# Cross attention beside a recurrence: a third bank for scores, a second for turns, a bank of its own for turned-back heads, and a new order

## The chip, the cores and the metric

One core of one Trainium2 chip. The metric is the device time of one execution in microseconds (us). The kernel before takes 1768.76 us, the median of three runs (1767.61 to 1770.76).

## What is computed

Two pre-norm decoder layers over `x` of 4 sequences, 512 tokens, 128 features; 16 heads of 8 features. Layer 0 is self-attention, cross attention to a context of 77 tokens, and a mixture of eight experts. Layer 1 starts with a linear recurrence over all 512 tokens in the place of self-attention, then cross attention to the same 77 tokens, then a second mixture of experts. Cut to what matters here:

```python
def step(S, ins):                       # layer 1, one token of the recurrence, per sequence and head
    r_t, w_t, k_t, v_t, a_t, b_t = ins
    Sa = jnp.einsum('bhvk,bhk->bhv', S, a_t)
    S = S * jnp.exp(w_t)[:, :, None, :] + Sa[..., None] * b_t[:, :, None, :] + v_t[..., None] * k_t[:, :, None, :]
    return (S, jnp.einsum('bhvk,bhk->bhv', S, r_t))
...
q = _rope((query @ wq.T + bq))          # layer 1, cross attention
k = _rope((key @ wk.T + bk))
scores = jnp.einsum('bqhd,bkhd->bhqk', q, k) / np.sqrt(D) + mask
attn = jax.nn.softmax(scores, axis=-1)
out = jnp.einsum('bhqk,bkhd->bqhd', attn, v) @ wo.T + bo
...
x = x + _L1_attn_ref(_layernorm(x), ...)
x = x + _L1_xattn_ref(_layernorm(x), ctx_1024, ctx_1024, ...)
x = x + _L1_ffn_ref(_layernorm(x), ...)
```

## The kernel before

**Chunks.** From the first mixture of experts on, the work goes in four chunks of 128 tokens of each sequence. A chunk's tokens are the 128 partitions. The recurrence must go through its chunks one after the other, so the kernel runs other work of later and earlier chunks beside it: in the steps of chunks 0 to 2 the experts of chunks 1 to 3, and in the end of chunk 2 and all of chunk 3 the cross attention of chunks 0, 1 and 2. The cross attention of chunk 3 and the last mixture of experts (`pe_ffn1` and its partners) come behind the recurrence.

**The recurrence** lives on VectorE (DVE). `dve_steps(dve, c, t0, t1)` issues the steps t0 to t1 of chunk c, two tokens in four instructions (L1051, L1054, L1056, L1059), each waiting for the one before. GpSimd (POOL) prepares blocks of 16 steps (`pool_pairs_a`, `pool_pairs_b`) and multiplies out the results; DVE adds `dve_dots` (L1013) and `dve_outputs` (L1096) once a block. A chunk's sequences go through memory: SyncE's queue (`sp_rec`) writes `dense` to `scr_seq` and reads it back as `seqs`, after `dve_rec_units` (L910, L915) has made the last two. A finished chunk goes through memory once more (`sp_out1`), is normalised and projected (`pe_out1` in three parts, "mean", "var", "wo"; `dve_out1_center`, `dve_out1_norm`, `dve_out1_residual`).

**Cross attention of layer 1**, signals `z`. Setup once: `pe_ctx1`, `act_ctx1`, `dve_ctx1`, `sp_ctx1` (context turned, keys and values projected, masks, keys copied into strips). For a chunk c: norm (`dve_norm_stats`, `dve_norm_apply`), turned (`pe_turn1`, `act_turn1`), projected (`pe_query1`), rotary tables applied (`dve_query1`) and copied by SyncE's queue into `q1_s` (`sp_query1`). Then for each sequence b, called a block here:

- `pe_scores1`: four groups of four matmuls, one bank a group; `dve_masked1` adds the mask to each group and then takes the maxima and their negatives;
- `act_exp1`: 16 exponentials on ScalarE (ACT);
- `pe_probs1`: four groups of four transposes into a bank; `act_probs1` copies each group out;
- `pe_weigh1`: 16 matmuls with the values; `act_heads1` copies the result out;
- `pe_back1`: four transposes; `dve_finish1` divides by the sums;
- after four blocks `pe_project1`, `act_project1`, `dve_residual1`.

The accumulator has eight banks. Before, cross attention uses four:

```python
score_bank = up_bank                    # two banks for scores
turn_bank, head_bank = y_bank           # one for every turn, one for the heads
...
pe.wait_ge(z.masked, n - 1)             # pe_scores1: group n takes the bank of group n - 2
...
pe.wait_ge(z.pT, 4 * n + g)             # pe_probs1: a group waits for ACT's copy of the one before
...
pe.wait_ge(z.hd, n)                     # pe_weigh1: waits for dve_finish1 of the block before
```

Every engine runs its instructions strictly in the order in which the program lists them, at the end of the kernel, by hand: on TensorE (PE) scores(0), scores(1), then for each block probs, weigh, scores of block + 2, back; on ACT probs, the exponentials of the next block, heads; on DVE the steps of the recurrence with `dve_masked1`, `dve_finish1` and the others written in between at fixed steps. In the text, masked(1,2) is `dve_masked1` of chunk 1, block 2, and so on; "at step 84" means ahead of it.

## Time and profile before

| what | value |
|---|---|
| median of three runs | 1768.76 us (1767.61 to 1770.76) |
| profiled execution: its own time | 1764.37 us |
| its span from first to last instruction | 1762.6 us |
| mean granted TensorE clock | 0.758 of full speed |
| busy: PE, DVE, ACT, POOL | 78%, 61%, 36%, 25% of the span |

The shares are averages over stages that have different limits: PE is over 90% busy in the first 700 us, DVE in most of 800 to 1200 us, and neither from 1200 us on. The sections below go by the stretch that the change touches, from 1124 us to 1583 us of the span. Times "at 1202.8" are us from the span's start. A wait is given as the trace gives it: the idle time of an engine ahead of an instruction and what ended it.

### The profile page before, as it was taken

The numbers are of one execution on the slowest core, as the hardware profiler recorded it, in microseconds if no ns is written. First come the engines' busy times: TensorE is split into PE (matmuls) and PEld (weight loads), VectorE is DVE, ScalarE is ACT, GpSimd is POOL, SyncE is SP. The second block draws the span as 40 slices with busy tenths as digits, with TensorE's granted clock in tenths as the row PEclk, the third lists the DMA queues.
The fourth block names the chain that finished last, engine by engine and source line by source line (L and its number), as shares of the span: only waits on it lengthen the run. The fifth ranks groups of instructions, "written<-read, shape, count | busy, mean of one in ns | idle before, by whom it ended". The sixth has DMA issues, their size and how long they took to land.

```text
span 1762.6 us, 23025 instructions
## 1 busy us (share of the span) xinstructions
PE 1366.0 (78%) x7876; PEld 743.1 (42%) x7876; DVE 1079.1 (61%) x3048; ACT 633.3 (36%) x1329; POOL 445.9 (25%) x854
## 2 busy tenths in 40 slices
PE   5999999999999979962286459345667774778887
PEld 2444444444444336642054237115456552553332
DVE  5666666555555312439989979997767644315554
ACT  0455555555555533420132122112414241332222
POOL 2223220000000000016546545563514311002222
PEclk7899999999989979986688669555555555555555
DMA  3000000000000101250241051140100000000000
GB/s 90 14 14 15 2 16 15 1 15 1 15 1 1 49 13 60 72 126 12 66 96 48 24 114 49 53 84 6 53 7 0 7 13 0 7 1 1 1 0 25
DMA packets 63284, 52.35 MB, mean 30 GB/s; under 512 B 6256, under 2 KB 51088, under 8 KB 63008
## 3 DMA queue, kind: packets, MB, share of 16 engines
q1 hardware_dynamic: 54856, 35.80, 8.8%
q10 hardware_dynamic: 8312, 15.09, 2.8%
q8 instruction: 63, 1.03, 0.2%
q14 instruction: 53, 0.43, 0.1%
HBM read 36.65 MB, written 8.39 MB: 26 GB/s over the span
## 4 chain that ended last, share of the span: by engine, by line
PE 28%; DVE 25%; issue 4%; ACT 4%; DMA 1%; POOL 1%; SPq 1%; ACTq 0%; POOLq 0%; DVEq 0%
DVE terms L1051 4%; DVE terms L1056 4%; PE st_bank L1313 4%; DVE hist L1059 3%; PE st_bank L1476 3%; DVE sums L1054 3%; PE st_bank L1296 2%; PE pv_bank L1296 2%; PE st_bank L775 2%; ACT p_T L1393 2%; PE st_bank L765 1%; DVE x_sb L831 1%; PE st_bank L1327 1%; PE pv_bank L765 1%; PE st_bank L1447 1%
## 5 line engine op out<-in xcount | busy, mean ns | idle before, releaser
L465 PE MATMUL st_bank<-q_t,k_t 32*128 32x512 f32 (+4 forms) x1152 | 351.2, 569 | 7.0 <-ACT probs L633 5.8
L633 ACT ACTIVATE probs<-st_bank 128x512 f32<-128x512 f32 (+3 forms) x576 | 273.3, 527 | 221.1 <-PE st_bank L465 217.8
L465 PEld LDWEIGHTS st_bank<-q_t,k_t 32*128 32x128 f32 (+1 forms) x1152 | 120.5, 181 | 181.5 <-ACT probs L633 122.1
L445 PE MATMUL smax_bank<-k_t,q_t 32*128 32x512 f32 (+3 forms) x490 | 180.4, 572 | 6.6 <-DMA k_t<-qk_f 5.9
L658 POOL TENSOR_SCALAR sdev<-meanvar 128x4 f32<-128x4 f32 x24 | 5.7, 238 | 569.5 <-DVE meanvar L535 569.5
L445 PE MATMUL mix_bank<-k_t,q_t 32*128 32x512 f32 (+3 forms) x270 | 141.2, 604 | 0.2 <-DVE turn_a L557 0.2
L485 PE MATMUL pv_bank<-probs,v_aug 128*32 128x512 f32 (+4 forms) x1152 | 134.3, 538 | 2.6 <-ACT heads_T L645 1.8
L445 PE MATMUL st_bank<-k_t,q_t 32*128 32x512 f32 (+3 forms) x264 | 134.8, 591 | 0.0
L775 PEld LDWEIGHTS st_bank<-down,hidden 128*128 128x128 f32 x1024 | 121.3, 195 | 27.7 <-DVE x_sb L831 16.1
L775 PE MATMUL st_bank<-down,hidden 128*128 128x128 f32 x1024 | 121.8, 278 | 13.7 <-DVE x_sb L831 13.7
L575 DVE TENSOR_REDUCE mx<-smax_bank 128x1 f32<-128x512 f32 x127 | 84.1, 686 | 47.5 <-PE smax_bank L445 23.8
L1051 DVE TENSOR_TENSOR terms<-hist,by_state 128x96 f32<-128x96 f32 x255 | 107.1, 420 | 6.7 <-DVE hist L1059 0.5
L1313 PE MATMUL st_bank<-ident,p 128*77 128x128 f32 x256 | 70.4, 429 | 45.6 <-ACT p_T L1393 45.6
L1059 DVE TENSOR_REDUCE hist<-terms 128x32 f32<-128x128 f32 x256 | 95.5, 373 | 8.8
L1056 DVE TENSOR_TENSOR terms<-sums,rows_kb 128x64 f32<-128x64 f32 x256 | 87.4, 341 | 8.8
L683 POOL TENSOR_SCALAR_AFFINE_SELECT probs<-probs 128x256 f32<-128x256 f32 x128 | 52.7, 412 | 157.9 <-ACT probs L633 157.9
L1385 ACT ACTIVATE p<-p,neg 128x77 f32<-128x77 f32 x256 | 65.5, 346 | 63.5 <-DVE neg L1364 63.5
L855 ACT ACTIVATE hidden<-st_bank 128x512 f32<-128x512 f32 x64 | 38.2, 597 | 132.4 <-PE st_bank L765 132.4
L1393 ACT ACTIVATE p_T<-st_bank 77x512 f32<-77x512 f32 x64 | 37.9, 593 | 126.0 <-PE st_bank L1313 126.0
L1296 PE MATMUL st_bank<-k_s,q_s 32*128 32x77 f32 x256 | 63.5, 422 | 24.8 <-DMA q_s<-turn_a 15.0
L765 PE MATMUL st_bank<-x_T,up 128*128 128x512 f32 x128 | 74.1, 662 | 6.0 <-ACT hidden L855 5.9
L1313 PEld LDWEIGHTS st_bank<-ident,p 128*77 128x77 f32 x256 | 50.2, 242 | 64.0 <-issue 63.4
(341 smaller groups left out, 2753.7 us busy)
## 6 DMA issues: line engine op xcount, KB each, us to landing
seqs<-scr_seq SPq DMA_DIRECT2D x40, 256.0 KB, 7.2
up<-in_up ACTq DMA_DIRECT2D x28, 256.0 KB, 2.9
down<-in_down ACTq DMA_DIRECT2D x28, 256.0 KB, 3.3
scr_seq<-dense SPq DMA_DIRECT2D x24, 256.0 KB, 2.3
q_t<-qk_f SPq DMA_DIRECT2D x32, 64.0 KB, 2.1
k_t<-qk_f SPq DMA_DIRECT2D x16, 73.6 KB, 2.2
x_sb<-in_x SPq DMA_DIRECT2D x4, 256.0 KB, 2.7
rope<-in_rope SPq DMA_DIRECT2D x1, 1024.0 KB, 6.1
```

The costliest lines, as they stand in the source:

```text
L445: m = pe.matmul(to[:, 0:w], q_t[at, g, qt * P:(qt + 1) * P], k_t[at, g, 0:w], start=True, stop=True)
L465: pe.matmul(score_banks[u % 3][0:kn, 0:T - q0], k_t[at, g, k0:k0 + kn], q_t[at, g, q0:T], start=True, stop=True).then_inc(a.st, 1)
L485: m = pe.matmul(pv_bank[32 * j:32 * j + 32, q0:T], v_aug[0:kn, kt, 4 * g + j, :], probs[0:kn, (2 * v + j // 2) % NPR, j % 2, 0:T - q0], st ...
L575: dve.tensor_reduce(mx[:, G % 2, qt, j:j + 1], src, AX.X, ALU.max).then_inc(a.mx_done, 1)
L633: act.activation(probs[0:kn, q % NPR, k, 0:T - q0], score_banks[u % 3][0:kn, 0:T - q0], ACT.Exp).then_inc(a.ex, 1)
L765: pe.matmul(up_bank[k % 2], up0[:, g % WS, n * P:(n + 1) * P], x0_T[:, :], start=True, stop=True).then_inc(f.up, 1)
L775: m = pe.matmul(y_bank[g % 2][:, b * P:(b + 1) * P], hidden[:, g % 2, n, b * P:(b + 1) * P], down0[:, g % WS, n, :], start=(n == 0), stop= ...
L1051: dve.tensor_tensor(terms[:, buf, s, 0:3, :, :], prev.unsqueeze(1).to_broadcast([P, 3, I, DH]), by_state[:, buf, :, :, s].unsqueeze(2).to_ ...
L1056: dve.tensor_tensor(terms[:, buf, s, 3:5, :, :], sums[:, buf, s, :, :].unsqueeze(3).to_broadcast([P, 2, I, DH]), rows_kb[:, buf, 1:3, :, s ...
L1059: dve.tensor_reduce(hist[:, buf, s, :, :], terms[:, buf, s, 2:6, :, :].rearrange("p x i k -> p i k x"), AX.X, ALU.add).then_inc(r.step, 1)
L1296: m = pe.matmul(score_bank[n % 2][:, g * SC:(g + 1) * SC], q1_s[at, g, b * P:(b + 1) * P], k1_s[at, g, b, :], start=True, stop=True)
L1313: m = pe.transpose(turn_bank[0:SC, j * P:(j + 1) * P], p1[:, b % 2, 4 * g + j, :], ident[:, :])
```

## The change

Banks. Scores get a third bank, used in turn over 18 slots a chunk (two query projections and 16 groups); the turns of probabilities alternate between two banks; the transposes of `pe_back1` and `pe_project1` go to a bank of their own, so `pe_weigh1` waits for ACT's copy (`z.o1`) and no more for DVE. The three banks are those of the recurrence's projections, and so `pe_out1` of chunks 2 and 3 keeps to one bank.

Places. The setup (`pe_ctx1`, the first part of `act_ctx1`, `dve_ctx1`) and the norm of chunk 0 move ahead, between steps 64 and 72 of chunk 2; `pool_clear1` (four memsets) and the POOL parts of the norms move ahead too. Nearly every place of cross attention between the recurrence's steps is new. `ctx1` shares the memory of `heads1`, and two filler tiles grow. The number of arithmetic instructions is the same.

```diff
-        score_bank = up_bank
-        turn_bank, head_bank = y_bank
+        score_bank = up_bank + [ring[2]]
+        turn_bank = [y_bank[0], mix]
+        head_bank, back_bank = y_bank[1], ring[1]
+        SLOTS = NPC + 2
...
+        def out1_bank(c, part):
+            return ring[("mean", "var", "wo").index(part) if c < 2 else 0]
...
+        def slot_bank(c, i):
+            return score_bank[(SLOTS * c + i) % 3]
+
+        def slot_free(pe, c, i):
+
+            if i >= 5:
+                pe.wait_ge(z.masked, per(c, NPC, i - 4))
+            elif i >= 3:
+                pe.wait_ge(z.turned, per(c, 2, i - 2))
+            elif c:
+                pe.wait_ge(z.masked, per(c - 1, NPC, NPC - 2 + i))
...
         def dve_query1(dve, c):
             if c:
                 dve.wait_ge(z.strip, per(c, 64, 0))
-            else:
-                dve.wait_ge(r.scr, 96 * NT)
...
-                if 4 * n + g:
-                    pe.wait_ge(z.pT, 4 * n + g)
+                if 4 * n + g >= 2:
+                    pe.wait_ge(z.pT, 4 * n + g - 1)
                 for j in range(4):
-                    m = pe.transpose(turn_bank[0:SC, j * P:(j + 1) * P], p1[:, b % 2, 4 * g + j, :], ident[:, :])
+                    m = pe.transpose(turn_bank[g % 2][0:SC, j * P:(j + 1) * P], p1[:, b % 2, 4 * g + j, :], ident[:, :])
...
         def pe_weigh1(pe, c, b):
             n = B * c + b
             if b:
-                pe.wait_ge(z.hd, n)
+                pe.wait_ge(z.o1, n)
...
         def pe_back1(pe, c, b):
-            pe.wait_ge(z.o1, B * c + b + 1)
+            n = B * c + b
+            pe.wait_ge(z.o1, n + 1)
+            if b:
+                pe.wait_ge(z.hd, n)
+            elif c:
+                pe.wait_ge(z.hT, c)
+            else:
+                pe.wait_ge(r.unit, 2 * NT)
...
@@ tensor
                 if c + 1 < NT:
                     pe_rec_turn(pe, c + 1)
+                    if c == 2:
+                        pe_ctx1(pe)
                     pe_rec(pe, c + 1)
...
                 pe_scores1(pe, c, 0)
-                if c == 1:
-                    pe_out1(pe, 2, "wo")
                 pe_scores1(pe, c, 1)
                 for b in range(B):
-                    if c == 0 and b == 3:
-                        pe_out1(pe, 2, "mean")
...
                     pe_back1(pe, c, b)
+                    if c == 1 and b == 0:
+                        pe_out1(pe, 2, "wo")
+                if c == 0:
+                    pe_out1(pe, 2, "mean")
+                pe_project1(pe, c)
                 if c == 0:
                     pe_out1(pe, 2, "var")
-                pe_project1(pe, c)
...
@@ vector
                 dve_rec_mix(dve, c + 1, range(4, 7))
-                dve_steps(dve, c, 64, 72)
+                if not second:
+                    dve_norm_stats(dve, 0, z, chunk(0))
+                dve_steps(dve, c, 64, 68)
+                if not second:
+                    dve_ctx1(dve)
+                dve_steps(dve, c, 68, 72)
                 dve_rec_norms(dve, c + 1)
+                if not second:
+                    dve_norm_apply(dve, 0, z, chunk(0))
                 dve_steps(dve, c, 72, 80)
...
             dve_steps(dve, 2, 80, 84)
...
             dve_query1(dve, 0)
-            dve_steps(dve, 2, 102, 112)
+            dve_steps(dve, 2, 84, 98)
             dve_masked1(dve, 0, 0)
-            dve_steps(dve, 2, 112, 118)
+            dve_steps(dve, 2, 98, 108)
+            dve_norm_stats(dve, 1, z, chunk(1))
             dve_masked1(dve, 0, 1)
...
-            dve_steps(dve, 3, 50, 54)
+            dve_steps(dve, 3, 38, 48)
+            dve_masked1(dve, 1, 2)
             dve_out1_residual(dve, 2)
-            dve_steps(dve, 3, 54, 58)
-            dve_masked1(dve, 1, 2)
...
             dve_masked1(dve, 2, 3)
-            dve_steps(dve, 3, 118, 122)
+            dve_steps(dve, 3, 108, 112)
             dve_finish1(dve, 2, 1)
-            dve_steps(dve, 3, 122, P)
+            dve_steps(dve, 3, 112, 120)
+            dve_finish1(dve, 2, 2)
+            dve_steps(dve, 3, 120, P)
             dve_outputs(dve, NT * NB - 1)
-            dve_finish1(dve, 2, 2)
             dve_finish1(dve, 2, 3)
             dve_residual1(dve, 2)
```

The steps ahead of which masked(c,b) stands, of chunk 2 (marked 2:) or chunk 3 of the recurrence:

| | before | changed |
|---|---|---|
| chunk 0 | 2:112, 2:118, 2:126, 8 | 2:98, 2:108, 2:118, 0 |
| chunk 1 | 42, 50, 58, 66 | 30, 38, 48, 56 |
| chunk 2 | 96, 102, 110, 118 | 82, 90, 100, 108 |

Query of chunk 0, 1, 2: before at steps 2:102, 32, 86; changed 2:84, 20, 74.

How the order moves, at three places.

On DVE at the end of the recurrence, before (`p`, `heads`, `rden` belong to cross attention, `hist` and `o_seq` to the recurrence; L1372 and L1374 are `dve_finish1`, L1379 the residual of chunk 2):

```order
L1054 TENSOR_REDUCE sums<-terms 128x8
L1056 TENSOR_TENSOR terms<-sums,rows_kb 128x64
L1059 TENSOR_REDUCE hist<-terms 128x32
L1096 TENSOR_REDUCE o_seq<-o_prod 128x16x4
L1372 RECIPROCAL rden<-st_bank 128x16
L1374 TENSOR_TENSOR heads<-st_bank,rden 128x128
L1372 RECIPROCAL rden<-st_bank 128x16
L1374 TENSOR_TENSOR heads<-st_bank,rden 128x128
L1379 TENSOR_TENSOR x_sb<-x_sb,st_bank 128x4x128
```

and the same place changed (the lines are now L1401, L1403, L1408):

```order
L1054 TENSOR_REDUCE sums<-terms 128x8
L1056 TENSOR_TENSOR terms<-sums,rows_kb 128x64
L1059 TENSOR_REDUCE hist<-terms 128x32
L1096 TENSOR_REDUCE o_seq<-o_prod 128x16x4
L1401 RECIPROCAL rden<-smax_bank 128x16
L1403 TENSOR_TENSOR heads<-smax_bank,rden 128x128
L1408 TENSOR_TENSOR x_sb<-x_sb,st_bank 128x4x128
```

One `dve_finish1`, that of block (2,2), has moved ahead of the recurrence's last eight steps, and one is left behind them.

On PE in chunk 1, before: scores (L1296) of block 0, then the recurrence's "wo" of chunk 2 (L1131, L1132, four times in all), then the scores of block 1:

```order
L1296 MATMUL st_bank<-k_s,q_s 128x77 x4
L1296 MATMUL pv_bank<-k_s,q_s 128x77 x4
L1296 MATMUL st_bank<-k_s,q_s 128x77 x4
L1296 MATMUL pv_bank<-k_s,q_s 128x77 x4
L1131 MATMUL st_bank<-bo1a,one_row 128x128
L1132 MATMUL st_bank<-w1a,o_n 128x128
```

and changed (L1315 scores, L1334 turns of probabilities, L1348 weigh, L1362 back, L1137 and L1138 "wo"):

```order
L1334 MATMUL st_bank<-ident,p 77x128 x4
L1334 MATMUL mix_bank<-ident,p 77x128 x4
L1348 MATMUL st_bank<-p_T,v_aug 32x128 x16
L1315 MATMUL pv_bank<-k_s,q_s 128x77 x4
L1315 MATMUL st_bank<-k_s,q_s 128x77 x8
L1315 MATMUL pv_bank<-k_s,q_s 128x77 x4
L1362 MATMUL smax_bank<-ident,o_T 128x128 x4
L1137 MATMUL smax_bank<-bo1a,one_row 128x128
L1138 MATMUL smax_bank<-w1a,o_n 128x128
```

The "wo" now stands behind the scores of block 2 and the back of block 0, and the turns of probabilities go to two banks in turn. The two score banks that both print as `st_bank` are different ones.

## Rows read from the trace of the kernel before

**Rows 1.** Busy time by stretch (us; each engine's busy and count, granted clock, DMA).
```profile
1172.60:1440.50 267.90, 178.93 (x1036) 139.84 (x1036) 193.29 (x518) 86.94 (x256) 92.83 (x198) 0.53 0.11 24
...
1509.00:1582.70 73.70, 58.42 (x358) 47.31 (x358) 16.71 (x33) 28.19 (x85) 0.00 (x0) 0.50 0.00 1
```

The engines stand in the order PE, weight load, DVE, ACT, POOL.

**Rows 2.** DVE's waits in 1172.6 to 1440.5 (us in total, times, longest).
```profile
DVE p L1359 <- PE st_bank L1296: 32.4, 21, 3.5
DVE turn_a L1270 <- PE st_bank L1260: 12.1, 2, 8.9
DVE p L1359 <- PE pv_bank L1296: 9.0, 21, 0.5
DVE x_sb L1379 <- PE st_bank L1346: 5.2, 2, 2.7
```

**Rows 3.** Timeline of DVE, masked(3,3) (start, duration, instruction, idle before).
```profile
1546.61 0.48 DVE L1359 TENSOR_TENSOR p<-pv_bank,mask 128x308 f32<-128x308 f32 x1 [0.39 <-PE pv_bank L1296]
1548.29 0.48 DVE L1359 TENSOR_TENSOR p<-st_bank,mask 128x308 f32<-128x308 f32 x1 [1.21 <-PE st_bank L1296]
1549.23 0.48 DVE L1359 TENSOR_TENSOR p<-pv_bank,mask 128x308 f32<-128x308 f32 x1 [0.46 <-PE pv_bank L1296]
```

**Rows 4.** Timeline of PE and ACT through block (3,1).
```profile
1535.09 1.06 PE L1313 MATMUL st_bank<-ident,p 128*77 128x128 f32 x4
...
1541.78 1.94 PE L1327 MATMUL st_bank<-p_T,v_aug 77*32 77x128 f32 x32
1542.38 4.09 ACT L1385 ACTIVATE p<-p,neg 128x77 f32<-128x77 f32 x16
1543.64 1.35 PE L1296 MATMUL st_bank<-k_s,q_s 32*128 32x77 f32 x5
...
1546.37 0.57 ACT L1401 ACTIVATE o_T<-st_bank 128x512 f32<-128x512 f32 x1
...
1549.13 1.11 PE L1334 MATMUL st_bank<-ident,o_T 128*128 128x128 f32 x4
1550.03 1.06 PE L1313 MATMUL st_bank<-ident,p 128*77 128x128 f32 x4
```

**Rows 5.** DVE's waits behind the recurrence, 1440.5 to 1462.
```profile
DVE rden L1372 <- PE st_bank L1334: 11.7, 2, 9.7
DVE x_sb L1379 <- PE st_bank L1346: 7.7, 1, 7.7
```

**Rows 6.** DVE: two starts of L1051 in its timeline; its group in 1172.6 to 1440.5.
```profile
1208.41 0.33 DVE L1051 TENSOR_TENSOR terms<-hist,by_state 128x96 f32<-128x96 f32 x1
...
1209.75 0.33 DVE L1051 TENSOR_TENSOR terms<-hist,by_state 128x96 f32<-128x96 f32 x1
...
L1051 DVE TENSOR_TENSOR terms<-hist,by_state 128x96 f32<-128x96 f32 x86 | 34.4, 400 | 2.0
```

**Rows 7.** Timeline of DVE: the setup's first instruction, then chunk 0's norm.
```profile
1172.63 0.31 DVE L1208 CAST pad_f<-pad_i 128x308 f32<-128x308 int32 x1
...
1176.22 0.86 DVE L532 BATCH_NORM_STATS2 stats<-x_sb 128x6 f32<-128x128 f32 x4
...
1181.50 2.68 DVE L541 TENSOR_SCALAR xn<-x_sb,meanvar,rstd 128x128 f32<-128x128 f32 x4
```

**Rows 8.** Timeline of SyncE's queue, 1165 to 1200.
```profile
1172.84 3.93 SPq L968 DMA_DIRECT2D seqs<-scr_seq  x6
...
1183.28 2.99 SPq L1235 DMA_DIRECT2D k_s<-k_full  x4
1194.80 2.38 SPq L1280 DMA_DIRECT2D q_s<-turn_a  x4
```

**Rows 9.** Timeline of PE: first scores of block (0,0); "wo" of the recurrence's chunk 2.
```profile
1198.69 1.34 PE L1296 MATMUL st_bank<-k_s,q_s 32*128 32x77 f32 x5 [9.51 <-DMA q_s<-turn_a]
...
1305.45 0.79 PE L1131 MATMUL st_bank<-bo1a,one_row 1*128 1x128 f32 x2 [8.74 <-DVE o_n L1148]
...
1310.51 0.80 PE L1132 MATMUL st_bank<-w1a,o_n 128*128 128x128 f32 x2
```

187 lines of the change are left out of this document (91 added, 96 removed).

## The prediction

> **What bounds the kernel now.** I read the busy time by stretch first, then DVE's waits inside the stretch, then the timelines of one block. In 1172.6 to 1440.5 DVE runs the rest of the recurrence with cross attention of three chunks between its steps, and no engine is near full: DVE is busy 193.3 of 267.9 us, PE 178.9 at a granted clock of 0.53, ACT 86.9 [rows 1]. The recurrence is a chain on DVE, so what DVE waits there is lost from the span. Its waits are nearly all for PE: 32.4 + 9.0 = 41.4 us ahead of the 48 masking instructions, 12.1 ahead of the query's, 5.2 ahead of residuals [rows 2]; with 3.5 of small ones (0.9 for the query's second half, 0.7, and 1.9 for POOL) it is 62.2, say 62.3. Then, behind the recurrence, DVE waits 11.7 + 7.7 us for the end of chunk 2 [rows 5], and cross attention of chunk 3 runs 73.7 us alone, with DVE busy 16.7 [rows 1]. There the chain is PE and ACT by turns, with one score bank of two and the one turn bank as its links.
>
> **A block without the recurrence.** Block (3,1) runs from 1535.09 to 1550.03, 14.94 us [rows 4]. Turns of probabilities: 1535.09 to 1541.78, 6.69 for four groups. A group needs about 1.03 by itself (four transposes of the back take 0.90, 1549.13 to 1550.03); the rest is the wait for ACT to empty the one bank. With two banks a group waits for the copy of the one before last, which is out about 1.9 after its group's start, against 2.06: no wait, 4.1. Weigh: 1541.78 to 1543.64, 1.9, unchanged. Scores: 1543.64 to 1549.13, 5.5. Two groups come 0.87 apart; the third comes 1.69 behind the second (waits of 0.39, 1.21, 0.46 [rows 3]), since it waits for the bank of the first, a round trip of 2.07 from the end of a mask to the next one's start. With three banks the fourth group meets that round trip, just in time: about 3.7. Back 0.9 to 1.0. Sum 4.1 + 1.9 + 3.7 + 1.0 = 10.7, and ACT's own work in it, four copies of 0.6, 4.1 of exponentials, 0.6 of heads [rows 4], is 7.1 and fits. So a full block gives back 4.2 us.
>
> **Term 1, chunk 3.** Blocks 0 and 1 give 4.2 each. Blocks 2 and 3 have no scores: 2.1 (block 2 then waits for ACT's exponentials and heads) and 2.6. The opening eight score groups and the first exponentials give 2.8. Sum 15.9, so 73.7 becomes 57.8. Nothing covers this: it is on the path in full.
>
> **Term 2, DVE's waits beside the recurrence.** I placed the new order with these durations. Two steps take 1.34 undisturbed, 1.40 with the disturbed ones in the mean (0.40 for L1051 against 0.33) [rows 6]; masks of a block 3.6 when nothing is late. New waits:
> - Twelve masked blocks. If PE is ahead, three groups stand ready and the fourth costs the round trip, 1.3 idle less gaps; if PE is late, the groups come 0.9 apart, with 1.2 idle. I take a little over 1.2 each: 14.7.
> - Queries 1 and 2: 1.8 each, 3.6 for 13.0, since the query now stands where PE has finished block 3's weigh, and PE no longer sits behind the recurrence's mean inside block (0,3).
> - Residuals 0 and 1: 1.8 and 3.0, since eight projection matmuls follow the last finish whatever the banks are. First scores of chunk 1: 1.3.
> - **A new wait for "wo".** It moves behind back(1,0), and the fourth group of scores(1,2) ahead of it needs the first mask of masked(1,2). "wo" takes 1305.45 to 1311.3, 5.9 [rows 9]. So it ends 0.5 + 1.0 + 1.0 + 5.9 = 8.4 after masked(1,2) starts, which takes 4.6; DVE's `dve_out1_residual` stands right behind: 3.9 idle.
> - **A new wait at the start.** SyncE's queue issues ten `seqs` reads and two of `seq_v`, then `k_s`, until 1186.3 [rows 8]. The query of chunk 0 now stands 18 steps earlier, but its strips queue behind those. The setup and the norm moved ahead of `dve_rec_units` delay that whole queue: setup 2.4 (1172.63 to 1176.22 less two steps), norm 1.1 and 1.1 to 2.7 [rows 7], and some 0.7 because POOL's four memsets now stand ahead of the difference that the mix of chunk 3 needs: 5.7 together. The queue is free at 1192.0, issues 2.4, and the first scores follow 1.5 after that (1197.2 to 1198.69 [rows 9]): 1195.9, first mask 1198.0. DVE gets there at 1191.6: 6.4 idle.
> - POOL 1.9 as before.
>
> Sum 14.7 + 3.6 + 4.8 + 1.3 + 3.9 + 6.4 + 1.9 = 36.6 for 62.3: 25.7 less. A finish of 0.5 moves in, POOL's 0.7 is paid, and the norm's second half gives 1.1 back (I take 1.5 for it in its new place, between 1.1 and the 2.7 of [rows 7], POOL being idle there). The recurrence's last reduction ends 25.6 earlier, at 1414.9 for 1440.5.
>
> On DVE the setup and the norm of chunk 0 are the same work in either place. PE's part of the setup I estimate at 9 us (eight small matmuls like those of "wo", 5.9 [rows 9], and six more instructions); it is hidden by PE's wait for the first mixed input of the recurrence's chunk 3. Without that cover the mix, and with it `dve_rec_units` and the queue, would be later by what sticks out, at most 9.
>
> **Term 3, behind the recurrence.** masked(2,3) moves from step 118 to 108 and finish(2,2) from behind to ahead. From the first scores of block (2,3), at 1389.1 in my placing, PE needs 4.7 for scores and back, 10.8 for block 2 and 8.0 for block 3: 1412.6. DVE is in the recurrence until 1414.9, then come the finish (0.5), turn, copy and projection (7.7, the wait of [rows 5]) and the residual (0.7): 1423.9, 9.0 behind the recurrence. Before it was 19.4 of waits and 2 of work [rows 5], 21.3. This gives 12.3. The stretch from there to chunk 3's first scores, 47 us (norm, routing, the recurrence's chunk 3 through memory, its norm and projection, the query), has no new bank and no moved place, and the experts behind have none either.
>
> **The sum.** 15.9 + 25.6 + 12.3 = 53.8. Against this I set 3 us for twelve handoffs that I took at their fastest (0.25 each), and get 51. The profiled execution takes 1764.37, its span 1762.6; the median of the runs is 4.4 above it. I predict for the median 1768.8 - 51 = 1718.
>
> What a banks rule would say: the Trainium skill, "TensorE: Matmul & The Clock Gate", section on the clock gate's oscillation, reports for one matmul kernel that double-buffering PSUM gave no further gain. By that, terms 1 and 2 would keep only what the places give, as in the first rival below. The rows here speak against it.
>
> **Rivals.**
>
> *The banks give nothing* (0.07). If something that I took as covered, ACT's sequence or PE's weight loads, holds the turns at 1.88 a group, a block stays at 14.9 and chunk 3 at 73.7; the earlier places then meet a PE that is late, and only the moved finish and the removed stall at block (0,3) remain, some 15 us: 1754. For it: ACT is the one that must follow. Against: PE's wait in each group is named as ACT's copy.
>
> *The places fit badly* (0.20). PE takes its instructions in order, so each fourth score group holds PE until DVE arrives, and PE's next block starts late. My placing has that, but if each of twelve blocks loses another 1.5 us, 18 us go: 1736.
>
> *A faster clock* (0.12). PE's stretch has a granted clock of 0.50 in chunk 3 and 0.53 beside the recurrence [rows 1], the lower of the two levels (1.2 GHz), with PE busy 58.4 of 73.7. The change closes PE's gaps. If the clock rises to the upper level (2.4 GHz), PE's 10.7 of a block fall under ACT's 7.1 to 8: chunk 3 gives another 10 to 12 and the projections 3 more, with a few us beside the recurrence: 1700. Against: PE had nine dense microseconds in each block, 1541.78 to 1550.03 [rows 4], and the clock stayed low. The Trainium skill, the same page, section on the clock gate, says that activity releases the throttle; by it this rival is the forecast.
>
> *Slower: DVE and PE in lockstep* (0.03). Terms 1 and 3 give 28.2 whatever DVE does beside the recurrence. The kernel becomes slower when DVE's waits beside the recurrence rise from 62.3 to over 90. That happens if a block's PE work cannot overlap DVE's steps at all, because each side always stands ahead of the other's next input: 12 x 10.7 = 128 of waits in place of 62.3, giving 1768.8 + 66 - 28 = 1807. The new places are 6 to 10 steps apart (7 to 8 us with masks 12), so a partial lockstep is what they would show first. Against: in the trace before, PE runs blocks at 14.9 with DVE's steps between.
>
> **How the numbers follow.** My forecast has 0.58, with its own range 1709 to 1730. The range takes in the clock's case at its near end and the bad places: 1701 to 1744, leaving out the banks' rival, lockstep and the clock's far end. Faster by over 0.2% (about what a measurement of this kernel can tell from no change): all cases but lockstep, 0.96; within 0.2%: 0.02; slower 0.02.
>
> **What would show it.** Right: in chunk 3, turns of probabilities in groups about 1.0 apart without PE waits, blocks of 10.7 us; masks with a wait of some 1.3 ahead of the fourth and none ahead of a ready third; one wait of some 6 us ahead of the first mask, one of 4 ahead of the recurrence's residual of chunk 2; the last reduction near 1415; residual of chunk 2 about 9 us after it. Wrong: blocks of 14.9 (banks), a clock well above 0.5 in chunk 3, or mask waits of several us in chunks 1 and 2 with PE idle before them (places).

## The result

The kernel after takes 1727.47 us (median of 9 runs, 1706.98 to 1730.49) against 1770.05 (10 runs): ratio 0.9708, 95% interval 0.9661 to 0.9754. On another chip it gave 1711.27 and 0.9681 (0.963 to 0.9732). The forecast was 1718, range 1701 to 1744. Most executions fall in two groups, near 1707 and near 1728; where a profile of each was taken, nearly all of the difference lay ahead of the stretch that the change touches. The profiled one takes 1728.05, its span is 1726.3.

The recurrence's first step (the first L1051) starts at 783.6 in the trace before and at 804.7 in this one. From there to the last instruction it is 979.0 before and 921.6 after: **57.4 less**, of which the 21.1 ahead of the first step hide a part. Every comparison of traces below is counted from the first step, and so leaves this out.

Busy time by stretch after, to be set beside [rows 1] (duration, then PE, weight load, DVE, ACT, POOL, granted clock, DMA). First the recurrence beside cross attention, from where `dve_rec_units(3)` is done, then to the residual of chunk 2, to the first scores of chunk 3, and chunk 3 from its first mask to its residual:

```profile
1199.00:1433.60 234.60, 150.89 (x1084) 124.72 (x1084) 187.42 (x507) 88.55 (x260) 92.21 (x196) 0.61 0.13 29
1433.60:1442.60 9.00, 6.94 (x20) 4.71 (x20) 1.11 (x3) 0.60 (x1) 0.26 (x2) 0.50 0.23 58
1442.60:1489.80 47.20, 19.03 (x45) 9.76 (x45) 19.78 (x62) 7.14 (x9) 5.82 (x7) 0.50 0.02 6
1491.90:1545.10 53.20, 44.29 (x346) 36.87 (x345) 16.48 (x33) 27.78 (x85) 0.00 (x0) 0.63 0.00 1
```

The third stretch has no changed part and is 47.2 in both traces. Three stretches moved. The recurrence's last reduction ends 656.9 behind the first step before, 628.9 after. The residual of chunk 2 comes 21.3 and then 9.0 behind that. Chunk 3, first mask to residual, takes 71.5 and then 53.2. That is 28.0 + 12.3 + 18.3 = 58.6, less 1.2 in the experts behind.

DVE's waits from 1198 to 1434 (us in total, times, longest), for [rows 2]:

```profile
DVE p L1388 <- PE st_bank L1315: 19.5, 13, 8.3
DVE p L1388 <- PE pv_bank L1315: 5.3, 6, 1.3
DVE x_sb L1158 <- PE smax_bank L1138: 4.6, 1, 4.6
DVE x_sb L1408 <- PE st_bank L1374: 3.2, 1, 3.2
DVE o_seq L1096 <- POOL o_prod L1080: 1.9, 1, 1.9
```

They sum to 34.5, for 62.2 before. The rows of both queries are gone, and "wo" (`dve_out1_residual`, L1158) is new. The timeline of DVE shows the two kinds of wait that are left at the masks: the first mask of all, and then masked(0,1), where three groups stand ready and the fourth does not. Eight of the twelve blocks are of this second kind, with 1.30 to 1.31; in (0,0) and (1,0) the groups come one by one instead, about 1.3 in all behind the first.

```profile
1221.94 0.48 DVE L1388 TENSOR_TENSOR p<-st_bank,mask1c 128x308 f32<-128x308 f32 x1 [8.30 <-PE st_bank L1315]
...
1234.72 0.44 DVE L1388 TENSOR_TENSOR p<-st_bank,mask1c 128x308 f32<-128x308 f32 x1
1235.08 0.47 DVE L1388 TENSOR_TENSOR p<-pv_bank,mask1c 128x308 f32<-128x308 f32 x1
1235.47 0.47 DVE L1388 TENSOR_TENSOR p<-st_bank,mask1c 128x308 f32<-128x308 f32 x1
1237.24 0.48 DVE L1388 TENSOR_TENSOR p<-st_bank,mask1c 128x308 f32<-128x308 f32 x1 [1.31 <-PE st_bank L1315]
```

Chunk 3 in the timelines of PE and ACT, to be read beside [rows 4]:

```profile
1508.27 0.66 PE L1362 MATMUL smax_bank<-ident,o_T 128*128 128x128 f32 x4 [1.25 <-ACT o_T L1430]
1508.76 0.60 PE L1334 MATMUL st_bank<-ident,p 128*77 128x128 f32 x4
1509.20 0.87 PE L1334 MATMUL mix_bank<-ident,p 128*77 128x128 f32 x4
1510.19 1.10 PE L1334 MATMUL st_bank<-ident,p 128*77 128x128 f32 x4
1511.10 1.06 PE L1334 MATMUL mix_bank<-ident,p 128*77 128x128 f32 x4
...
1512.68 4.09 ACT L1414 ACTIVATE p<-p,neg 128x77 f32<-128x77 f32 x16
1516.67 0.58 ACT L1430 ACTIVATE o_T<-st_bank 128x512 f32<-128x512 f32 x1
1517.31 1.11 PE L1362 MATMUL smax_bank<-ident,o_T 128*128 128x128 f32 x4 [1.02 <-ACT o_T L1430]
1519.37 0.59 ACT L1422 ACTIVATE p_T<-st_bank 77x512 f32<-77x512 f32 x1 [2.12 <-PE st_bank L1334]
```

Four groups of turns follow each other from 1508.76 without a wait, 3.3 for the four at a clock that changes between them (0.60 and 1.10 for the same four transposes); before they took 6.69 [rows 4]. From one turn back to the next, 1508.27 to 1517.31, a block takes 9.0. And between the two turns back PE waits for one thing, ACT's copy of the heads (L1430), which comes when the sixteen exponentials ahead of it on ACT are done. The experiments come back to this row.

### The profile page after: what moved, and what is told of

The parts are those of the page before. It is cut to its first block, busy times and chain, and to the rows that moved or that the text cites. A ratio compares the mean times of both kernels' runs of the same rounds, so it can differ in the third digit from the quotient of the medians.

```text
span 1726.3 us, 23036 instructions
## 1 busy us (share of the span) xinstructions
PE 1347.8 (78%) x7876; PEld 722.8 (42%) x7876; DVE 1077.2 (62%) x3048; ACT 632.9 (37%) x1329; POOL 445.7 (26%) x854
## 4 chain that ended last, share of the span: by engine, by line
DVE 30%; PE 21%; issue 4%; ACT 2%; SPq 2%; DMA 1%; POOL 1%; ACTq 0%; POOLq 0%; DVEq 0%
DVE terms L1051 5%; DVE terms L1056 5%; DVE hist L1059 4%; DVE sums L1054 3%; PE st_bank L1505 3%; PE st_bank L775 2%; PE st_bank L765 2%; PE st_bank L1315 2%; DVE x_sb L831 1%; PE pv_bank L765 1%; PE st_bank L1476 1%; SPq L968 1%; PE smax_bank L1493 1%; DVE dots L1013 1%; DVE o_seq L1096 1%
## 5 line engine op out<-in xcount | busy, mean ns | idle before, releaser
L465 PE MATMUL st_bank<-q_t,k_t 32*128 32x512 f32 (+4 forms) x1152 | 359.7, 586 | 7.1 <-ACT probs L633 5.8
L485 PE MATMUL pv_bank<-probs,v_aug 128*32 128x512 f32 (+4 forms) x1152 | 140.3, 561 | 2.4 <-ACT heads_T L645 1.8
L1315 PE MATMUL st_bank<-k_s,q_s 32*128 32x77 f32 x352 | 60.1, 376 | 68.4 <-DMA q_s<-turn_a 36.6
L1051 DVE TENSOR_TENSOR terms<-hist,by_state 128x96 f32<-128x96 f32 x255 | 107.2, 420 | 6.8 <-DVE hist L1059 0.5
L1315 PEld LDWEIGHTS st_bank<-k_s,q_s 32*128 32x128 f32 x352 | 55.7, 279 | 75.1 <-DMA q_s<-turn_a 39.8
L831 DVE SCALAR_TENSOR_TENSOR x_sb<-st_bank,gates,x_sb 128x128 f32<-128x128 f32 x128 | 35.9, 343 | 55.2 <-PE st_bank L775 55.1
L765 PE MATMUL pv_bank<-x_T,up 128*128 128x512 f32 x128 | 70.2, 632 | 0.0
```

The costliest lines, as they stand in the source:

```text
L465: pe.matmul(score_banks[u % 3][0:kn, 0:T - q0], k_t[at, g, k0:k0 + kn], q_t[at, g, q0:T], start=True, stop=True).then_inc(a.st, 1)
L485: m = pe.matmul(pv_bank[32 * j:32 * j + 32, q0:T], v_aug[0:kn, kt, 4 * g + j, :], probs[0:kn, (2 * v + j // 2) % NPR, j % 2, 0:T - q0], st ...
L765: pe.matmul(up_bank[k % 2], up0[:, g % WS, n * P:(n + 1) * P], x0_T[:, :], start=True, stop=True).then_inc(f.up, 1)
L1051: dve.tensor_tensor(terms[:, buf, s, 0:3, :, :], prev.unsqueeze(1).to_broadcast([P, 3, I, DH]), by_state[:, buf, :, :, s].unsqueeze(2).to_ ...
L1315: m = pe.matmul(slot_bank(c, i)[:, g * SC:(g + 1) * SC], q1_s[at, g, b * P:(b + 1) * P], k1_s[at, g, b, :], start=True, stop=True)
```

## The experiments

All but the first two rows were timed in five rounds beside the kernel before on the same chip. Columns: ratio with interval; then, from the profiled execution, the first step's start, the time from there to the end, the part of it to the last reduction, the residual of chunk 2 behind that, and chunk 3 from its first mask to its residual.

| kernel | ratio | first step | to the end | to last reduction | residual 2 | chunk 3 |
|---|---|---|---|---|---|---|
| before | 1 | 783.6 | 979.0 | 656.9 | 21.3 | 71.5 |
| after | 0.9708 (0.9661-0.9754) | 804.7 | 921.6 | 628.9 | 9.0 | 53.2 |
| after again | 0.9681 (0.963-0.9732) | 788.0 | 921.9 | 629.0 | 9.0 | 53.3 |
| layout | 1.0002 (0.9965-1.004) | 788.1 | 979.7 | 657.6 | 21.3 | 71.5 |
| banks, old places | 0.9666 (0.9618-0.9714) | 783.9 | 923.8 | 629.0 | 13.9 | 52.7 |
| places, old banks | 0.9955 (0.992-0.9989) | 787.4 | 968.9 | 658.5 | 10.5 | 71.6 |
| two score banks | 0.9753 (0.9699-0.9808) | 795.8 | 932.6 | 640.4 | 9.0 | 52.6 |
| one turn bank | 0.9899 (0.9853-0.9945) | 787.4 | 958.8 | 651.1 | 10.5 | 68.9 |
| split masks | 0.9597 (0.9556-0.9639) | 805.2 | 908.6 | 617.2 | 9.0 | 54.2 |
| strips on ACT | 0.9636 (0.9586-0.9685) | 786.8 | 911.1 | 622.0 | 9.0 | 51.6 |
| heads of chunk 3 on DVE | 0.9641 (0.9576-0.9706) | 804.4 | 917.4 | 630.8 | 9.0 | 50.5 |
| split, strips, "wo" early | 0.9535 (0.9482-0.9587) | 789.1 | 902.9 | 611.7 | 9.0 | 54.0 |
| heads and back in one bank | 0.965 (0.9591-0.971) | 798.3 | 923.4 | 630.7 | 9.0 | 53.2 |
| split, strips, heads | 0.9538 (0.9487-0.9589) | 787.9 | 893.9 | 609.0 | 9.0 | 47.7 |

These are single executions, and one size of their scatter has to be known before small differences are read. In five of these executions chunk 3 has the banks and the order of the kernel after ("after" twice, "split masks", "strips on ACT", and the one with "wo" early), and it took 51.6 to 54.2, with a granted clock of 0.67 at the short end and 0.59 at the long one. The experts behind chunk 3, which no kernel here changes, took 178.1 to 181.3. A difference of under 3 us in chunk 3, or of that size in the time to the end, is therefore not yet the work of an edit.

### After again, and the layout of memory

The kernel after, unchanged:

> The changed kernel unaltered. Counted from the first step of the recurrence to the end, both theories expect 921.6 us again (before: 979.0), and between them nothing differs. The clock theory: the 21 us that its profiled execution lost ahead of the recurrence are a stretch of low granted clock in code that the change leaves alone, so executions fall in two groups, near 1707 and near 1728, and a profile near 1707 has its first recurrence step near 784. The layout theory: the 21 us belong to the change, and no execution comes in at 1707 with a first step near 784.

It started its recurrence at 788.0 instead of 804.7, and from there took the same: 921.9 against 921.6. So the stages ahead of the recurrence vary between executions of one kernel, and it is in them that these two executions differ. Whether the 21 us ahead came from memory that the change lays out differently was tried with the kernel before and the two enlarged allocations of the change:

```diff
-room = sf("room", [P, 2272])
+room = sf("room", [P, 2784])
-gap = sx("gap", [P, 1632])
+gap = sx("gap", [P, 2144])
```

> The kernel before with the two filler tiles grown as in the change, and nothing else. The clock theory: 0.995 to 1.005 of before, the first recurrence step within 3 us of 784 or 21 later by chance. The layout theory: other addresses cost the part ahead of the recurrence some 20 us, ratio 1.01 or more, first step near 805.

1.0002 (0.9965 to 1.004), and 979.7 from the first step for 979.0: the layout does nothing that can be told from noise, in either direction.

### Banks alone, places alone

The banks and their waits of the kernel after, with the four lists of instructions (PE, DVE, ACT, POOL) of before:

```diff
-                dve_steps(dve, c, 64, 68)
-                if not second:
-                    dve_ctx1(dve)
-                dve_steps(dve, c, 68, 72)
+                dve_steps(dve, c, 64, 72)
...
-            dve_steps(dve, 2, 84, 98)
+            dve_steps(dve, 2, 102, 112)
             dve_masked1(dve, 0, 0)
```

> The changed kernel with the orders of all four engines put back to those of before: the banks alone. My theory (the banks shorten PE's blocks): chunk 3 from first scores to residual 55 to 58 us instead of 73.7; masks wait some 10 less beside the recurrence; the queries' waits of 13 fall by 8; residual of chunk 2 about 6 sooner after the recurrence: 42 us less than before in all, ratio near 0.976. The rival (the new places are what gains beside the recurrence): chunk 3 gives its 18, the rest stays as it was, DVE's waits beside the recurrence 55 or more: ratio 0.988 to 0.990.

And the new places with the old banks:

```diff
-score_bank = up_bank + [ring[2]]
+score_bank = up_bank
-turn_bank = [y_bank[0], mix]
+turn_bank = [y_bank[0], y_bank[0]]
-head_bank, back_bank = y_bank[1], ring[1]
+head_bank, back_bank = y_bank[1], y_bank[1]
... (and the waits that belong to these banks)
```

> The changed kernel with two score banks, one turn bank, and heads and their transposes in one bank: the new places alone. My theory: chunk 3 stays at 73 to 74; beside the recurrence the masks now come earlier than PE can have them, waits 55 to 75 where before had 62; the finish moved ahead gives little: ratio 0.990 to 1.005. The rival (places gain): waits beside the recurrence fall below 45, residual of chunk 2 10 us sooner after the recurrence: ratio 0.980 or less.

The banks alone give 0.9666, as much as the whole change; the places alone 0.9955. I had expected less of the banks: 42 us less than before, and they give 55.2 (923.8 for 979.0). DVE's waits from 1170 to 1413 in the kernel with the banks and the old places:

```profile
DVE p L1388 <- PE st_bank L1315: 16.6, 15, 3.5
DVE turn_a L1292 <- PE st_bank L1284: 6.0, 1, 6.0
DVE x_sb L1408 <- PE st_bank L1374: 6.0, 2, 3.4
DVE p L1388 <- PE pv_bank L1315: 5.2, 6, 1.3
DVE o_seq L1096 <- POOL o_prod L1080: 1.9, 1, 1.9
DVE turn_b L1292 <- PE pv_bank L1284: 0.9, 1, 0.9
```

36.6 in all, for 34.5 with the new places. The new places take the query's 6.9 away and 2.8 of the residuals' 6.0, and put in 4.6 for "wo" and a first mask that waits 8.3; the last reduction ends 629.0 behind the first step with either. Part of the queries' wait falls to either: of the 13.0 before, 6.9 are left with the banks alone, 10.8 with the places alone (10.0 and 0.8 in its trace), nothing with both. What the places do give in the end lies behind the recurrence: the residual of chunk 2 comes at 9.0 instead of 13.9.

### Which bank

Two score banks in the kernel after:

```diff
-score_bank = up_bank + [ring[2]]
+score_bank = up_bank
... (slot_bank and slot_free go by two banks)
```

> The kernel after with two score banks in place of three; turn banks, heads, back and all places as in the kernel after. Measured in spans from the recurrence's first step to the last instruction, which leave out the stretch ahead of it (979.0 before, 921.9 after, 968.9 for the new places on the old banks): my sizing gives a full block alone 1.8 more (the fourth group again comes a round trip behind the third), the opening eight groups 2.2, so chunk 3 alone about 6 longer (59 instead of 53.2 from its first mask to its residual); beside the recurrence DVE waits for the third and the fourth group, 1.2 more in most of twelve blocks, about 12; behind it 2. Sum 20: about 942, ratio to before 0.979. Rival, banks that work only together (each alone leaves the round trip of the other): over 930 of the 47 come back with either one missing, so 955 or more, ratio 0.986 and up. Rival, the turn bank is all: under 928, ratio 0.971.

One turn bank:

```diff
-turn_bank = [y_bank[0], mix]
+turn_bank = [y_bank[0], y_bank[0]]
...
-                if 4 * n + g >= 2:
-                    pe.wait_ge(z.pT, 4 * n + g - 1)
+                if 4 * n + g:
+                    pe.wait_ge(z.pT, 4 * n + g)
```

> The kernel after with one bank for the turns of probabilities in place of two; all else as in the kernel after. My sizing: 2.6 in each of chunk 3's four blocks, about 10 (63 from its first mask to its residual); beside the recurrence PE's block takes 13.3 instead of 10.7, which is longer than many of the gaps that the new places leave, so some masks meet a late PE again: 5 to 15, I take 9; behind the recurrence blocks 2 and 3 of chunk 2 give 3. Sum 22: 944 from the first step to the end, ratio 0.980. Rival, banks that work only together: 955 or more, ratio 0.986 and up. Rival, the score banks are all: under 928, ratio 0.971. If score and turn banks are additive, this run and the run with two score banks lose together about 45, the whole difference of 47 to the kernel with the new places on the old banks.

Heads and the turn back in one bank:

```diff
-head_bank, back_bank = y_bank[1], ring[1]
+head_bank, back_bank = y_bank[1], y_bank[1]
...
@@ pe_weigh1 @@
-                pe.wait_ge(z.o1, n)
+                pe.wait_ge(z.hd, n)
```

> The kernel after with heads and the turn back in one bank, as before the change; three score banks, two turn banks and the places stay. Two score banks cost 10.7 and one turn bank 36.9 from the first step to the end, together 47.6 of the 47.0 that all three cost, so by addition nothing is left for this one: theory 920 to 923, ratio 0.967 to 0.969. My own sizing had put nothing on it. Rival: it matters only where the other two are there (the turn back of block b must wait for finish(b-1) of DVE, which beside the recurrence stands 4 to 8 us behind): 3 to 10 longer, 925 to 932, ratio 0.970 to 0.974.

From the first step to the end, against 921.8: two score banks 10.8 longer, one turn bank 37.0, heads and back together 1.6 (beside the recurrence, 630.7 for 628.9). The sum, 49.4, is near the 47.1 that all three cost together (968.9), so the banks do not need each other: that rival falls, and little was left for the heads' own bank, as the last theory said. But the places of the cost are not where I put them. The third score bank gives 11.4 beside the recurrence, as expected (12), and in chunk 3, where I expected 6, nothing shows: 52.6 against 53.2. PE's turns back of blocks 0 to 2 in chunk 3 with two score banks:

```profile
1512.53 1.12 PE L1360 MATMUL smax_bank<-ident,o_T 128*128 128x128 f32 x4
...
1522.44 1.11 PE L1360 MATMUL smax_bank<-ident,o_T 128*128 128x128 f32 x4
...
1532.36 1.12 PE L1360 MATMUL smax_bank<-ident,o_T 128*128 128x128 f32 x4 [3.58 <-ACT o_T L1428]
```

(Lines from 1264 on stand two lower here than in the kernel after.) The first two have no wait for ACT, where the kernel after has 1.25 and 1.02 ahead of the first two. The slower scores used up PE's slack ahead of the copy of the heads, and the blocks come 9.92 and 9.91 apart, for 9.04 and 9.91 with three banks.

The totals of chunk 3 hide something else. Up to the third turn back this run took 37.9 and the kernel after 35.4 (36.9 in its second profile). What stands behind it is the same work with no scores in it, and there the clock differs, here first the kernel after and then two score banks:

```profile
1527.20:1545.10 17.90, 15.45 (x78) 11.30 (x78) 1.79 (x5) 3.49 (x6) 0.00 (x0) 0.50 0.01 1
```

```profile
1532.40:1547.10 14.70, 12.27 (x78) 8.87 (x78) 1.76 (x5) 3.41 (x6) 0.00 (x0) 0.73 0.01 2
```

So the third score bank may be worth up to 2.5 us in chunk 3, which a faster clock in the last part covered here. That is within the scatter of unchanged code (35.4 to 38.0 up to the third turn back, in the five executions named above), and far from 6 in any case.

The second turn bank gives more than sized: 22.1 beside the recurrence (9 expected) and 15.7 in chunk 3 (10). Beside the recurrence the queries' waits are back, 10.0 + 1.5, which I had not counted, and the granted clock there is 0.52 for 0.61. In chunk 3 the clock differs too; the stretch with one turn bank:

```profile
1498.20:1567.10 68.90, 53.20 (x347) 42.35 (x346) 16.52 (x33) 28.08 (x85) 0.00 (x0) 0.50 0.00 1
```

0.50 throughout, for 0.63 with two turn banks. PE's busy time of chunk 3 is 53.2 here and 44.3 there for the same matmuls. So the 37.0 are the bank and the clock together. They can be told apart in the last part of chunk 3, behind the third turn back, which the kernel after also ran at 0.50: 20.8 with one turn bank and 17.9 with two, 2.9 for the bank alone; at 0.73 it took 14.7, another 3.2 for the clock.

### The wait at the fourth mask

```diff
             for j in range(4):
                 m = 4 * n + j
+                if j == 3 and then:
+                    dve_steps(dve, *then)
                 dve.wait_ge(z.sc, m + 1)
...
-            dve_masked1(dve, 0, 1)
-            dve_steps(dve, 2, 108, 118)
+            dve_masked1(dve, 0, 1, (2, 108, 110))
+            dve_steps(dve, 2, 110, 118)
```

> The kernel after, with one pair of the recurrence's steps (four instructions, 1.34 us) moved from behind each of the twelve masked blocks beside the recurrence to between its third and its fourth mask. The trace of the kernel after has DVE idle 1.30 to 1.31 ahead of each fourth mask with the first three ready. Theory: that wait is the round trip over a score bank (mask done, matmuls, semaphore), and DVE's own other work covers it: eleven or twelve waits of 1.3 go, 14 to 16 in all, less about 1 where PE is handed its next group no later but ACT its maxima 1.3 later; from the first step to the end 908, ratio to before 0.960. Rival, PE is what sets the pace beside the recurrence: the exponentials start 1.3 later in each block, PE's probabilities with them, and the waits come back at the later masks and residuals; gain under 4, 918 to 922, ratio 0.966 to 0.968.

908.6, where the theory had 908, but not in its parts. Beside the recurrence it gave 11.8, for the 14 to 16 of the theory, which had taken all twelve blocks at 1.3, while eight have that wait and four have less ahead of the fourth mask (12.3 in all, of which 0.4 is left). Chunk 3 took 1.0 more, at a clock of 0.59, and the experts behind 2.1 less, both with no edit of theirs. masked(0,1) in DVE's timeline:

```profile
1235.36 0.47 DVE L1390 TENSOR_TENSOR p<-st_bank,mask1c 128x308 f32<-128x308 f32 x1
1235.74 0.35 DVE L1051 TENSOR_TENSOR terms<-hist,by_state 128x96 f32<-128x96 f32 x1
...
1236.69 0.37 DVE L1059 TENSOR_REDUCE hist<-terms 128x32 f32<-128x128 f32 x1
1236.98 0.68 DVE L1096 TENSOR_REDUCE o_seq<-o_prod 128x64 f32<-128x512 f32 x1
1237.57 0.47 DVE L1390 TENSOR_TENSOR p<-st_bank,mask1c 128x308 f32<-128x308 f32 x1
```

The 1.31 ahead of the fourth mask is gone, filled with steps of the recurrence. The wait was a round trip over a bank, not a lack of PE's time.

### The wait at the first mask

```diff
@@ sync @@
-            sp_ctx1(sp)
-            sp_query1(sp, 0)
@@ scalar @@
+            sp_ctx1(act)
             act_turn1(act, 0)
+            sp_query1(act, 0)
```

> The kernel after, with the eight strip transfers of chunk 0 (k_s and q_s) issued from ACT's queue, not from SyncE's, where they stand behind the recurrence's reads. In the trace of the kernel after DVE is idle 8.3 ahead of the first mask. Theory: that is the queue's order; issued elsewhere the strips land some 15 us earlier, the first scores stand ready, and the wait of 8.3 goes (the fourth mask's 1.3 stays); ACT, waiting with nothing else to do there, is not late. From the first step to the end 913.6, ratio 0.962 to 0.963. Part of it may come back as a wait at the second or third masks, since PE and ACT started blocks earlier only by what DVE gained. Rival, the strips are late for another reason (their transfers share the DMA engines with the recurrence's reads and land no earlier): gain under 3, 919 to 922, ratio 0.967.

The first mask waits 1.24 (8.30 in the kernel after), and 911.1 is lower than the 913.6 expected:

```profile
1196.58 0.48 DVE L1388 TENSOR_TENSOR p<-st_bank,mask1c 128x308 f32<-128x308 f32 x1 [1.24 <-PE st_bank L1315]
```

So it was SyncE's queue. Of the 10.7, 7.0 lie beside the recurrence; 1.7 came in chunk 3, where the granted clock was 0.67 instead of 0.63, and the other 2.0 in the stretches behind it, with no change to the code of either.

### All three edits, with "wo" early

```diff
                 pe_scores1(pe, c, 0)
+                if c == 1:
+                    pe_out1(pe, 2, "wo")
                 pe_scores1(pe, c, 1)
...
-                    if c == 1 and b == 0:
-                        pe_out1(pe, 2, "wo")
```

> The kernel after with three edits at once: the step pair between third and fourth mask, the strips of chunk 0 on ACT's queue, and "wo" of the recurrence's chunk 2 ahead of scores(1,1) rather than behind back(1,0). The first gave 13.1 from the first step to the end (921.8 to 908.6), the second 10.7 (to 911.1). Theory: DVE's waits beside the recurrence are separate terms and add up: 13.1 + 10.7 + 3 to 4.6 for "wo" = 27 to 28; 894, ratio to before 0.952, DVE idle beside the recurrence about 9. Rival, PE becomes the pace beside the recurrence once DVE's waits are out (PE's work there is 0.67 busy and its blocks meet masks 12 to 16 us earlier): half comes back as waits ahead of the first to third masks of chunks 1 and 2; 903 to 908, ratio 0.957 to 0.960.

902.9, the rival's number by another way. Beside the recurrence the split and the strips alone would give 610.2 (11.8 and 7.0 off 629.0), and the three give 611.7. The last kernel below, which has the two without "wo", reached 609.0: those two add up, and "wo" loses 1.5 to 2.7 where a gain of 3 to 4.6 was expected. The rest of the distance to 894 is 3.7 that were no gain of these edits: the theory added 13.1 and 10.7, in which 2.0 of shorter experts stand twice, and 1.7 that the run of the strips had gained in chunk 3 did not come again. In DVE's timeline masked(1,1), then the residual that "wo" feeds:

```profile
1291.36 0.48 DVE L1390 TENSOR_TENSOR p<-st_bank,mask 128x308 f32<-128x308 f32 x1 [6.72 <-PE st_bank L1315]
...
1308.46 0.67 DVE L1158 TENSOR_TENSOR x_sb<-x_sb,smax_bank 128x512 f32<-128x512 f32 x1
```

The 4.6 ahead of the residual is gone, and scores(1,1) come 6.7 late, since "wo" stands ahead of them on PE. Not the general slowing that the rival named, but one wait exchanged for a longer one.

### The heads of chunk 3

```diff
+        def dve_heads1(dve, c, b):
+            n = B * c + b
+            dve.wait_ge(z.pv, n + 1)
+            dve.wait_ge(z.o1t, n)
+            dve.tensor_copy(o1_T[:, :, :], head_bank.rearrange("p (g q) -> p g q", g=4)).then_inc(z.o1, 1)
...
-                    act_heads1(act, c, b)
+                    if c < 3:
+                        act_heads1(act, c, b)
...
@@ vector @@
             for b in range(3):
                 dve_masked1(dve, 3, b)
+            dve_heads1(dve, 3, 0)
             dve_finish1(dve, 3, 0)
+            dve_heads1(dve, 3, 1)
             dve_masked1(dve, 3, 3)
```

> The kernel after, with ACT's copy of the heads in chunk 3 (four instructions of 0.58) made by DVE instead, which is busy 16.5 of the 53.2 us there. The run with two score banks had a chunk 3 of 52.6, no longer than the 53.2 of the kernel after, so my sizing of the third score bank there was wrong. Theory: with two turn banks the chain in chunk 3 runs over ACT, whose copy of the heads stands behind sixteen exponentials (4.1 us), with PE's turn back and the next probabilities behind that copy; ACT then waits 1.24, 2.12 and 2.39 ahead of the first copies of blocks 1 to 3. With the heads off ACT the next block's probabilities are turned while the exponentials still run, and 0.58 plus each of those waits goes: 1.8 + 2.7 + 3.0 = 7.5, less 1 where masks come later; chunk 3 alone 46 to 47, from the first step to the end 915, ratio to before 0.964. Rival, PE and its clock set the pace in chunk 3: gain under 2, 920 to 922.

50.5: between the theory (46 to 47) and the rival. The run of the strips reached 51.6 with ACT's copies in place, at the same clock of 0.67, so this total alone does not decide. ACT's first copies of blocks 1 and 2, and DVE's first copy of the heads:

```profile
1513.49 0.69 DVE L1436 COPY o_T<-st_bank 128x512 f32<-128x512 f32 x1
1516.30 0.59 ACT L1422 ACTIVATE p_T<-st_bank 77x512 f32<-77x512 f32 x1 [6.89 <-PE st_bank L1334]
...
1525.06 0.59 ACT L1422 ACTIVATE p_T<-st_bank 77x512 f32<-77x512 f32 x1 [1.44 <-PE st_bank L1334]
```

Blocks 2 and 3 gained; block 1 lost, because I had put its copy behind the masks of block 2, which themselves waited for scores. The last kernel mends that and keeps "wo" where the change put it:

```diff
-            for b in range(3):
+            for b in range(2):
                 dve_masked1(dve, 3, b)
+            dve_heads1(dve, 3, 0)
+            dve_masked1(dve, 3, 2)
             dve_finish1(dve, 3, 0)
```

> The kernel after with the split masks and the strips on ACT's queue, "wo" left where the kernel after has it, and the heads of chunk 3 copied by DVE, now the first of them between the masks of blocks 1 and 2. Two readings are tried. First: in the run of three edits "wo" ahead of scores(1,1) took DVE's wait of 4.6 away and put one of 6.7 ahead of a mask; back in its place DVE's waits beside the recurrence should be about 16 instead of 18.6. Second: in the run with the heads on DVE the first copy came at 1513.49, behind the masks of block 2, when its matmuls had been done since about 1506.6, and ACT waited 6.9 for block 1's turns; moved ahead of these masks block 1 gains as blocks 2 and 3 did. Theory: beside the recurrence 610 (611.7 in the run of three), chunk 3 alone 47 (54.0), so 894 from the first step to the end, ratio to before 0.951 to 0.953. Rival, chunk 3 is bound by its masks and PE, not by ACT's order: chunk 3 stays at 50 or more and the sum at 898 to 902, ratio 0.954 to 0.956.

893.9 from the first step, chunk 3 47.7, beside the recurrence 609.0: the theory's 894, 47 and 610. ACT's first copies of blocks 1 to 3:

```profile
1475.48 0.59 ACT L1424 ACTIVATE p_T<-st_bank 77x512 f32<-77x512 f32 x1 [3.98 <-PE st_bank L1334]
...
1484.25 0.59 ACT L1424 ACTIVATE p_T<-st_bank 77x512 f32<-77x512 f32 x1 [1.44 <-PE st_bank L1334]
...
1490.93 0.58 ACT L1424 ACTIVATE p_T<-st_bank 77x512 f32<-77x512 f32 x1
```

Here the clock can be held fixed. Up to the third turn back of chunk 3 this kernel took 33.1 at 0.60, and the kernel of the three edits, which has ACT's copies, 38.0 at 0.59: 4.9 for the copies. Behind it the two took 14.6 and 16.0, at 0.86 and 0.61, and what of this is clock is open.

This is the fastest kernel here: median 1688.37 (1681.07 to 1701.72), 0.9538 (0.9487 to 0.9589). By the ratio alone it cannot be told from the kernel of the three edits, 0.9535; from the first step the one profile of each has it 9.0 ahead.

## Why the prediction was right, and where it was not

**Term 1, chunk 3** (15.9; measured 18.3). Right that nothing covers it and that turns of probabilities lose their waits. Two things inside are wrong. The step "scores 5.5 to about 3.7" and the 2.8 of the opening, together the 6 that I expected of the third score bank, are mis-sized: with two score banks chunk 3 is no longer, and at most 2.5 may be theirs. And "ACT's own work in it is 7.1 and fits" counted ACT's work and not its order. ACT copies the heads behind the exponentials, and PE's turn back and next turns wait for that. With that copy on DVE and placed well, the part up to the third turn back falls from 38.0 to 33.1 at one clock, and chunk 3 to 47.7. That the total was close is luck in part: the granted clock went from 0.50 to 0.63, which the prediction had as a rival and named as a sign of being wrong, and PE's busy time from 56.3 (first mask to residual) to 44.3. The blocks took 9.0 to 9.9, not 10.7. With one turn bank the clock stayed at 0.50, and chunk 3 lost 15.7 where the wait alone was sized 10.

**Term 2, beside the recurrence** (25.6; measured 28.0, waits 34.5 for the forecast 36.6). Four items stand as predicted: the waits within the twelve masked blocks, 14.6 in all (14.7), "wo" 4.6 (3.9), the residual 3.2 (3.0), POOL 1.9. The first scores of chunk 1 cost 2.0 (1.3), and residual 0, forecast at 1.8, did not wait. The first mask waited 8.3, not 6.4: the queue was held back by 6.9 (393.5 from the first step to the end of `dve_rec_units(3)`, 386.6 before) instead of 5.7. The queries were mis-sized: 9.4 forecast, and all 13.0 went. So was the cause that I named for it, their new places and PE's. The banks alone took 6.1 of it and the places alone 2.2. With the banks in, the places took the other 6.9 and brought it back as waits for "wo" and at the first mask: the banks with the old places reach the same 629.0, so in sum the new places give nothing beside the recurrence.

**Term 3, behind the recurrence** (12.3; measured 12.3, 9.0 from the last reduction to the residual as forecast). With the old places it is 13.9, with the old banks 10.5: the banks alone give 7.4, the places alone 10.8, so either gets most of it.

**The sum.** 51 forecast, 57.4 from the first step on. The 6.4 between them are 2.4 and 2.4 of terms 1 and 2 and the 2.8 set against the sum for handoffs, which nothing in the traces asks for, less the 1.2 by which the experts were longer. The stretch ahead took 21.1 back in the profiled execution. The median lies at 1727, in the slower of two groups; on the second chip, with most executions in the other, it was 1711. That my 1718 is within 10 of both is luck: it lies between two groups that the prediction does not know of. Two readings in the prediction are a little off and carry nothing: the setup's 3.6 less two steps is 2.2 or 2.3, not 2.4, and 1541.78 to 1550.03 are 8.3 us, not nine.

**The rivals.** *The banks give nothing* falls: they give all but 2.0 of the 57 from the first step on, or all but 4.5 of 58.6 with the experts behind left out, which ran 2.3 shorter in that execution. The Trainium skill, "TensorE: Matmul & The Clock Gate", section on the clock gate's oscillation, reports no further gain from double-buffering PSUM for its matmul kernel; here the measurement decides, 0.9666 for banks alone, because a turn and the copy that empties it stood in one chain. *The places fit badly* falls in its form (PE did not start blocks late) and is true in another: they bring no time where they were to bring most. *A faster clock* came in part, 0.61 beside the recurrence for 0.53 and 0.63 in chunk 3 for 0.50, and the time did not reach its 1700 because ACT's order held the blocks at 9.0 to 9.9. The Trainium skill, under the same title, section on the clock gate, says that activity releases the throttle; the traces agree in direction, 0.50 with one turn bank and 0.59 to 0.68 with two. They also show the same work behind the third turn back at 0.50 in one execution of the kernel after and at 0.60 in the other, and why, no run shows. *Lockstep* falls: most blocks beside the recurrence wait 1.3, and DVE's waits there are 34.5, where lockstep needed over 90. How much of chunk 3's 18.3 is clock and how much is banks is separated only for its last part; up to the third turn back no run has two turn banks at 0.50.

## What to carry to other kernels

When two engines hand blocks over through banks, give the second bank to the pair whose round trip stands inside one chain (here turns and their copies, 37.0 of 47.1, with the clock that came with it), and fill the round trip that remains with the waiting engine's other work: a pair of steps between the third and the fourth mask gave 11.8 beside the recurrence. Check an engine that "fits" by its order too: one copy behind sixteen exponentials held up everything behind it. And undo the places and the banks separately before crediting either, since a move that takes one wait away can put an equal one elsewhere.

## What the runs showed of the hardware

The stages ahead of the recurrence, which no kernel here changes, ended anywhere from 783.6 to 805.2 in fourteen profiled executions. The difference goes with the granted clock. The stretch up to the first step in the trace before and in the one after:

```profile
0.00:783.60 783.60, 730.81 (x4970) 340.02 (x4970) 410.63 (x1201) 374.68 (x757) 91.77 (x187) 0.95 0.11 29
```

```profile
0.00:804.70 804.70, 751.26 (x4970) 345.43 (x4970) 410.88 (x1201) 375.00 (x757) 91.81 (x187) 0.92 0.11 29
```

The same 4970 matmuls keep PE busy 20.5 longer, and the other engines are the same within 0.4, the weight loads apart. Over all fourteen: 0.94 or 0.95 where the first step starts between 783.6 and 789.1 (nine executions), 0.93 at 795.8 and 798.3, 0.92 at 804.4, 804.7 and 805.2. Why the clock stays at its lower level for longer in some executions, no run here shows. Up to 21 us, over 1% of the time, is as much as many changes to this kernel give, so the ratio of two medians is a coarse tool for it. The time from the first step is a finer one: 921.6 and 921.9 in the two profiles of the kernel after. It is not exact either: chunk 3 and the experts behind it scatter by some 3 us each.
